# Knot weights on ScalarE, and a new order of the first steps of set-up, in a graph network kernel

## The edit

- GpSimd no longer makes the knot weights. ScalarE makes them as relu(1 - |n - 4a|), with five Abs and one Relu activation for each of the two axes, behind chunk 1's copies. VectorE clips the attributes to [0, 1] ahead of that.
- GpSimd issues the 88 early gathers right behind the first 12, and makes `col_no` behind them.
- SyncE loads the edge lists ahead of chunk 1 of x.
- VectorE takes chunk 0's results off ahead of the edge lists' first arithmetic, and chunk 1's between it and the bucket arithmetic; some clears move behind chunk 1, and the counts of chunks 0 and 1 come after the bucket arithmetic.
- ScalarE copies chunk 0 ahead of its wait for the keys.

```diff
 # SyncE
             load_x(0, 0, CH)
+            load_edges()
             load_x(0, 1, CH)
-            load_edges()
             load_spline()
 # GpSimd
             for m in range(3):
                 gather_x(0, m)
-            knot_weights()
             for j in range(EARLY):
...
+            pool.wait_ge(hats_ready, 2)
+            nc.gpsimd.iota(col_no[:, 0:XC], [[1, XC]], base=0, channel_multiplier=0,
+                           allow_small_or_imprecise_dtypes=True).then_inc(col_no_ready, 1)
             after_initial(pool)
 # ScalarE
+            turned_x(0, 0, CH)
             act.wait_ge(keys_ready, 1)
...
-            chunks(act, turned_x)
+            def knot_distances(d):
+                for n in range(K):
+                    last = nc.scalar.activation(hat[d][:, :, n], attr2[:, :, d], ACT.Abs,
+                                                bias=row_no[:, n:n + 1], scale=-float(K - 1))
+                last.then_inc(knots_apart, 1)
+            def knot_weights(d):
+                act.wait_ge(knots_apart, d + 1)
+                nc.scalar.activation(hat[d][:, :, :], hat[d][:, :, :], ACT.Relu, bias=one[:, 0:1],
+                                     scale=-1.0).then_inc(hats_ready, 1)
+            def body_x(i, s, n):
+                turned_x(i, s, n)
+                if isinstance(i, int) and i == 0:
+                    for d in range(2):
+                        knot_distances(d)
+                        knot_weights(d)
+            chunks(act, body_x, 1)
 # VectorE
-            for t in (root, w1, w2):
-                v.memset(t[:, :], 0.0)
-            v.memset(xs[:, COLS:XC, :], 0.0)
-            v.memset(hist[:, :], 0.0)
-            for t in edge_rows:
-                v.memset(t[:, :, :], 0.0)
+            v.memset(root[:, :], 0.0)
...
+            root_steps(0, 0, CH)
             dve.wait_ge(edges_in, 16 * 6)
...
+            v.tensor_scalar(attr2[:, :, :], attr2[:, :, :], 0.0, 1.0, ALU.max, ALU.min)
...
             dve.sem_inc(keys_ready, 1)
+            root_steps(0, 1, CH)
+            for t in (w1, w2):
+                v.memset(t[:, :], 0.0)
...
-            chunks(dve, root_body)
+            for s in range(2):
+                count_buckets(s)
+            chunks(dve, root_body, 2)
...
-            dve.wait_ge(hats_ready, 1)
+            dve.wait_ge(hats_ready, 2)
```

More of the change, by code:

```diff
@@ L254, in gnn_program @@
         rooted = sem("rooted")
-        hat_steps, hats_ready = sem("hat_steps"), sem("hats_ready")
+        knots_apart, hats_ready, col_no_ready = sem("knots_apart"), sem("hats_ready"), sem("col_no_ready")
         init_stored = pair("init_stored")
@@ L319, in cols, with chunks @@
             return (2 * i + s) * CH
-        def chunks(eng, body):
-            body(0, 0, CH)
-            body(0, 1, CH)
+        def chunks(eng, body, begun=0):
+            for s in range(begun, 2):
+                body(0, s, CH)
             with eng.Fori(1, HALF - 1) as i:
@@ L555, in load_edges @@
             def load_edges():
-                for row, to in ((src, src_row), (dst, dst_row)):
+                for row, to in ((dst, dst_row), (src, src_row)):
                     sp.dma_start(to[:, 0:MAIN], row[0:MAIN * P].rearrange("(p t) -> p t", p=P)).then_inc(edges_in, 16)
@@ L721, in scatter @@
                                                  bounds_check=bound[RT - 1], oob_is_err=True, **add).then_inc(done, 16)
[L723 to L753, removed]
             def gather_x(j, m, some=range(G)):
@@ L1412, in _, with root_steps @@
             dve.sem_inc(root_ready, 1)
+            def root_steps(i, s, n):
+                wait(dve, init_stored[s], 32 * i)
+                for step, k, c, n in steps_at(i, s, n, 0):
+                    w = min(STEP, n - c)
+                    nb, per = -(-w // B), min(B, w)
+                    dve.wait_ge(mixed, step + 1)
+                    o = psum[:, 2 + k, 0:nb * (P + B)].rearrange("p (b f) -> p b f", f=P + B)
+                    v.tensor_tensor(
+                        xs[:, ds(cols(i, s) + c, w), :].rearrange("p (b a) d -> p b a d", b=nb),
+                        o[:, :, 0:per * D].rearrange("p b (a d) -> p b a d", d=D),
+                        bias_b[:, :].unsqueeze(1).unsqueeze(1).to_broadcast([P, nb, per, D]), ALU.add)
+                    v.tensor_copy(node_in[s][0][:, c:c + w, 0].rearrange("p (b a) -> p b a", b=nb),
+                                  o[:, :, P:P + per]).then_inc(unmixed, 1)
+                dve.wait_ge(unmixed, step + 1)
+                dve.sem_inc(rooted, 1)
+            root_steps(0, 0, CH)
             dve.wait_ge(edges_in, 16 * 6)
@@ L1430, in _ @@
             dve.sem_inc(keys_ready, 1)
+            root_steps(0, 1, CH)
+            for t in (w1, w2):
+                v.memset(t[:, :], 0.0)
+            v.memset(xs[:, COLS:XC, :], 0.0)
+            v.memset(hist[:, :], 0.0)
+            for t in edge_rows:
+                v.memset(t[:, :, :], 0.0)
             part, column = keys[:, :, 1], keys[:, :, 2]
@@ L1471, in root_body @@
             def root_body(i, s, n):
[L1472 to L1485, removed]
+                root_steps(i, s, n)
                 count_buckets(2 * i + s)
-            chunks(dve, root_body)
+            for s in range(2):
+                count_buckets(s)
+            chunks(dve, root_body, 2)
             dve.wait_ge(totals_out, 1)
@@ L1680, in _ @@
                                         in1=bucket_start[:, 2:3], op0=ALU.is_le, op1=ALU.mult))
+            dve.wait_ge(col_no_ready, 1)
             v.tensor_scalar(rank_path, col_no[:, 0:NSTEPS + 8], bucket_start[:, 3:4], None,
```

## The computation

```python
p = pseudo * (K - 1)                       # pseudo [E, 2] in [0, 1], K = 5
fl = jnp.floor(p); frac = p - fl
b = jnp.where(offsets[None] == 0, 1.0 - frac[:, None, :], frac[:, None, :])
basis = jnp.prod(b, axis=-1)               # 4 knots of 25 have a weight
...
msg = jnp.einsum('es,esf->ef', basis, gathered)
x_root = x @ root_weight
alpha = x_root[row] @ att_weight[:F_OUT] + msg @ att_weight[F_OUT:]
...
return out + x_root + bias
```

## Baseline

| | before |
|---|---|
| time, median of 3 (lowest, highest) | 4498.82 us (4497.62, 4499.94) |
| the profiled execution's own time | 4495.83 us |
| its span | 4493.6 us |
| busy: PE, DVE, ACT, POOL | 62%, 80%, 22%, 73% |
| first gather of states issued (POOL) | 198.30 us |
| VectorE's first step that uses them | 204.77 us |

### One profiled run, no edit

The page is one execution under the profiler, slowest core; times in us unless marked ns, Lnnn a source line. Parts: engine busy times, 40 slices in busy tenths (PEclk is TensorE's granted clock), DMA queues, the critical chain, the costliest instruction groups (busy, mean ns, idle before and its releaser), DMA issues.

```text
span 4493.6 us, 58468 instructions
## 1 busy us (share of the span) xinstructions
PE 2784.5 (62%) x9670; PEld 1580.5 (35%) x9670; DVE 3616.3 (80%) x10237; ACT 974.5 (22%) x2517; POOL 3259.5 (73%) x2936
## 2 busy tenths in 40 slices
PE   5577777777777760000037777785777775777776
PEld 4455455454545440000013333453333332333332
DVE  7599898999999888663048888797888887888888
ACT  2233333333332322231001111263000022000002
POOL 7777777777777777787778888267777744777770
PEclk9655555555555555555567778897788887888878
DMA  8400000000000004432111111142000023000025
GB/s 271 121 14 13 12 12 13 13 13 13 12 13 13 13 13 150 133 112 67 26 22 24 24 24 24 28 133 79 12 12 12 12 93 144 12 12 12 12 63 171
DMA packets 194920, 221.21 MB, mean 49 GB/s; under 512 B 111661, under 2 KB 169916, under 8 KB 194874
## 3 DMA queue, kind: packets, MB, share of 16 engines
q1 hardware_dynamic: 55706, 167.50, 11.1%
q0 software_dynamic: 87584, 46.82, 6.7%
q10 hardware_dynamic: 51584, 6.41, 0.9%
HBM read 114.29 MB, written 106.23 MB: 49 GB/s over the span
## 4 chain that ended last, share of the span: by engine, by line
POOL 30%; issue 17%; DVE 7%; DMA 4%; PE 2%; ACT 1%; DVEq 1%; POOLq 0%; SPq 0%; ACTq 0%
POOL xg L820 19%; POOL by_dst L808 10%; DMA edge_rows<-by_dst 3%; DVE small L1807 1%; DVE small L1788 1%; POOL xg L827 1%; DMA x<-arena 1%; DVE xs L1745 1%; DVE arena L1821 0%; ACT arena L995 0%; DVE small L1816 0%; ACT at_four L1117 0%; PE psum L1296 0%; PE psum L1313 0%; PE psum L1320 0%
## 5 line engine op out<-in xcount | busy, mean ns | idle before, releaser
L1296 PE MATMUL psum<-arena 128*128 128x256 f32 (+1 forms) x2928 | 1220.2, 550 | 1097.8 <-DVE arena L1916 1092.2
L820 POOL DMA_INDIRECT xg<-x,at_four x1173 | 1235.5, 1053 | 352.6 <-issue 316.4
L1296 PEld LDWEIGHTS psum<-arena 128*128 128x128 f32 x2928 | 576.4, 246 | 1743.7 <-DVE arena L1916 1742.7
L1914 DVE TENSOR_SCALAR arena<-row_no,keys 128x128 f32<-128x128 f32 x1464 | 414.3, 283 | 456.2 <-ACT arena L1128 235.9
L1916 DVE SCALAR_TENSOR_TENSOR arena<-attr,keys,arena 128x256 f32 (+1 forms) x1464 | 711.8, 486 | 3.4
L1927 DVE TENSOR_TENSOR xs<-xs,psum 128x256 f32 x1470 | 604.8, 411 | 1.7 <-DVE xs L1927 1.1
L808 POOL DMA_INDIRECT by_dst<-edge_rows,at_four x391 | 445.2, 1139 | 131.9 <-issue 118.9
L763 POOL DMA_INDIRECT xg<-in_x_dram,at_four x303 | 314.9, 1039 | 112.2 <-issue 90.5
L1220 PE MATMUL psum<-w_b,arena 32*128 32x160 f32 x784 | 341.2, 535 | 0.0
L1218 PE MATMUL psum<-w_a,arena 128*128 128x160 f32 x784 | 327.5, 520 | 1.2 <-ACT arena L934 1.2
L948 ACT ACTIVATE arena<-arena,one 128x512 bf16<-128x512 bf16 x392 | 250.7, 710 | 139.2 <-DVE arena L1541 139.2
(11 more groups left out here) (218 smaller groups left out, 4738.7 us busy)
## 6 DMA issues: line engine op xcount, KB each, us to landing
x<-arena SPq DMA_DIRECT2D x48, 768.0 KB, 5.9
xg<-x,at_four POOLq DMA_INDIRECT x1173
state_even<-arena SPq DMA_DIRECT2D x16, 840.0 KB, 5.4
state_odd<-arena SPq DMA_DIRECT2D x16, 840.0 KB, 7.1
arena<-state_even SPq DMA_DIRECT2D x16, 840.0 KB, 4.5
arena<-state_odd SPq DMA_DIRECT2D x16, 840.0 KB, 7.1
arena<-x SPq DMA_DIRECT2D x16, 768.0 KB, 5.2
x_plain<-arena SPq DMA_DIRECT2D x16, 768.0 KB, 3.2
```

Of the source, the lines that this page charges most:

```text
L820: nc.gpsimd.indirect_dma_start(xg[m][:, t, :], None, xt[l], bass.IndirectOffsetOnAxis(at_four[m][:, t:t + 1], 0), bounds_check=bound[NT - ...
L1296: nc.tensor.matmul(bank(b, HB * w), picked[b], spread_flat[b][:, 0:HB * w], start=True, stop=True).then_inc(step_out, 1)
L1914: v.tensor_scalar(picked[b], row_no[:, :], keys[:, ds(t, 1), 1], None, ALU.is_equal)
```

## Forecast, written ahead of the run

The prediction took GpSimd to set set-up's pace, then VectorE's own chain, capping the gain at 24.14 us. 24 less 3 us for a later chunk 2 gave 21 us: 4478 us, 8 times in 10 between 4470 and 4486.

## On the chip

The kernel now needs 0.77% less time.

| | before | after |
|---|---|---|
| median of 4 (lowest, highest) | 4499.38 us (4497.62, 4499.94) | 4466.43 us (4457.44, 4468.22) |
| the profiled execution's own time, its span | 4495.83, 4493.6 us | 4457.44, 4455.4 us |
| first gather of states issued (POOL) | 198.30 us | 156.83 us |
| VectorE's first step that uses them | 204.77 us | 183.08 us |

The ratio is 0.9923, with a 95% interval from 0.9906 to 0.9941: faster by 33 us. A second comparison of the same changed kernel, beside its own runs of the kernel before, gave 4466.14 us against 4492.22 us, ratio 0.9939 (0.9922 to 0.9955): faster by 26 us. The changed kernel took the same time in both; the kernel before took 7 us less in the second, and no run here says why. The profiled execution of after (4457.44 us) is the quickest of its four, 9 us under their median, so its trace shows more gain than the medians do.

A forecast was written before the change was run, and what follows sets the result against it.

The forecast's parts named there:

- GpSimd gets 42 us back, 4 us less for a later start: Set-up, GpSimd: knot weights leave its order, 42.05 us; keys ready 4 us later; gather of states starts near 160 us.
- Chunk 0's results, put at some 9 us on VectorE: Set-up, VectorE: four steps on chunk 0 before the edge arithmetic, some 9 us; keys ready near 25 us instead of 21.
- VectorE's own chain then ends last: Set-up, VectorE: its chain had ended about 24 us before the states came, so at most 24.14 us can be won.
- Chunk 2 begins about 3 us later on VectorE: Set-up, VectorE: chunk 2 begins between 44 and 51 us, most likely 3 us later than 45.48 us.
- ScalarE makes the weights in 8 to 10 us: Set-up, ScalarE: knot weights take some 8 to 10 us, by its 0.48 us copies, during VectorE's bucket arithmetic.
- The stages behind keep their pace: Loop behind set-up: it keeps its pace, set by GpSimd's own issues; no gain or loss counted.
- The way to a slower end: Set-up: ScalarE's weights and slow first steps delay chunks 1 and 2 by over 24 us; slower by over 0.2%: 0.04.

## Afterwards

### Why the prediction was right in set-up and too small in the whole

**The main cause: GpSimd's knot weights held the first gather of states, and without them set-up ends earlier by 18 to 22 us; the same edit made the last layer 10 us faster, by shifting VectorE's loop there by two instructions.** Set-up: VectorE's first step that uses states came at 204.77 us before, and at 183.08 and 186.89 us in two profiles after. Last layer: first to last gather took 535.7 us before, and 524.9 and 525.3 us after. Together that makes the 26 us of the second comparison (4492.22 to 4466.14 us): 17.9 and 10.4 us in the profile taken with it, beside the one profile of the kernel before, less some 2 us in the stages between.

- *GpSimd gets 42 us back, 4 us less for a later start.* The 42 us were right, the 4 us too many: its first gather of states went from 198.30 to 156.83 us in the first profile after and to 159.40 us in the second (the last 2.42 us of that a wait for the stores of initial states), where 160 us was forecast; and its start came only 1.1 and 1.8 us later (22.14 us before, 23.22 and 23.98 us after). Chunk 0's results, put at some 9 us on VectorE, took 4.6 and 5.3 us.
- *VectorE's own chain then ends last, so no more than 24 us can be won in set-up.* Right, and shown: GpSimd then stands idle for 19.78 us, and when operations that nothing uses made its first gather of states 15.7 us later in the changed kernel, VectorE's step stayed (187.01 beside 186.89 us) and so did the time (4463.84 beside 4466.14 us).
- *Chunk 2 begins about 3 us later on VectorE, set-up wins 21 us.* Right in the main: 47.49 and 48.04 us in the two profiles instead of 45.48 us, and 21.7 and 17.9 us won.
- *ScalarE makes the weights in 8 to 10 us, while VectorE does its bucket arithmetic.* A little small: 11.9 us (twice 4.03 and 1.93 us). In the new order they stay hidden: VectorE begins chunk 2 at 47.49 us with no wait. With the weights alone moved, in the old order, VectorE waited 6.72 us for chunk 2 and its step came at 190.25 us; with the order alone moved, nothing was won (4492.74 beside 4492.22 us). In the whole time the weights alone took 4466.44 us, as the full change did, so what the order adds to set-up, 3 to 7 us, was not seen there.
- *The stages behind keep their pace.* This is the step that failed: the sum had no term for the later stages, and the last layer gave 10 us. Its 391 gathers are issued by GpSimd with a constant 122.0 us of idle time between them, and one issue took 1069 ns in the mean before and 1041 ns after: 10.9 us. It is not chance between executions. In every one of eight profiles it follows VectorE's code: 1068 to 1070 ns, and 8.74 to 8.75 us for a turn of VectorE's loop, in the three whose VectorE instructions stand where they stood before; 1041 to 1044 ns, and 8.51 us, in the five where the change's clip of the attributes and one wait more put that loop two places later. These two instructions added to the kernel before won it alone (4482.43 beside 4491.48 us, ratio 0.998 from 0.997 to 0.999), and without them the changed kernel lost it again: its last layer took 535.4 us, and the whole 4472.44 us, beside 4491.48 us for the kernel before. Why the place changes the turn stays open.
- *The range.* 21 us off 4499 us gave 4478 us; 10 us more gives 4468 us, and 4466.43 us was measured. That this sum fits so well is in part luck: from the 4492.22 us of the second comparison it gives 4461 us, and 4466.14 us was measured. What remains between the 33 us of the first comparison and the 26 us of the second is in the times of the kernel before (4499.38 and 4492.22 us), and stays open.
- *The way to a slower end*, ScalarE's weights holding up the chunks by more than was won, is real in kind but not in size: 7.6 us on chunk 2 with the weights alone (53.10 instead of 45.48 us).

### What to carry to other kernels

Read from the wait that ends last how much a shorter chain can give: the next chain behind it was 24 us away, and that bounded a saving of 42 us. Work that is moved to another engine needs a place there in which nobody waits for that engine; here the new order of the rest, made for that, was worth 3 to 7 us of set-up by the profiles, and nothing that could be seen in the whole time. When an edit adds or drops an instruction ahead of a tight loop on an engine, compare the loop's turns in the traces before the gain is put down to the edit's purpose, and test it by adding the same number of harmless instructions to the old kernel.

### What the runs showed of the hardware

The turn of a loop on VectorE with the same instructions cost 0.94 or 1.18 us of idle time, by whether two instructions more stand ahead of it. The last layer's copy of the loop reacted, the third layer's did not: there a turn of 8 steps took 8.62 us in the median in both kernels, in the last layer 8.74 us before and 8.51 us after. What makes the difference no run here shows.

GpSimd's gather issues took longer where they met VectorE's loop at a certain point. In the last layer of the kernel before, sorted by when the nearest start of L1916 lies (128x256, 0.48 us, both inputs in SBUF): the 135 issues that begin 0.1 to 0.3 us behind it took 1.167 us in the mean, the 147 that begin 0.1 to 0.3 us ahead of it 1.013 us. A start of L1916 fell 0.1 to 0.3 us ahead of an issue or 0.7 to 0.9 us into it (mostly both, as its starts lie about 0.9 us apart) for 146 of the 391 issues before, and for 61 after. At some 0.15 us each, 85 such meetings less are about 13 us, an estimate, beside the 10.9 us that the issues gained. The Trainium skill, "SBUF — State Buffer", section "Who interferes with whom", says that a VectorE instruction with two SBUF inputs contends with a GpSimd instruction that reads SBUF; these rows agree, with some 0.15 us for a meeting. They do not show that L1916 is the one that is met, as the three instructions of a step follow each other in a fixed order.

The 26 operations on 128x140 values that held GpSimd took 16.62 us, 0.64 us each, where the rate of the row of 1176 values (3.18 us) had given 0.38 us.
